# Moving the due times by which a schedule orders the work of a macaron block

## The chip, the cores and the metric

The kernel runs on one core of a Trainium2 chip. The metric is the device time of one execution in microseconds (us), taken as the median of three runs. The profile is one further execution, recorded by the hardware profiler.

## The reference

```python
def _layernorm(x, axis=-1, eps=1e-05):
    m = jnp.mean(x, axis=axis, keepdims=True)
    v = jnp.var(x, axis=axis, keepdims=True)
    return (x - m) / jnp.sqrt(v + eps)

# x is (4, 2048, 256) float32, H = 16 heads of D = 16
def _L0_attn_ref(x, W_attn, b_attn, W_proj, b_proj):
    kqv = x @ W_attn + b_attn
    q, k, v = jnp.split(kqv, 3, axis=2)           # each to (B, H, T, D)
...
    att = jnp.einsum('bhqd,bhkd->bhqk', q, k) * scale
    att = jnp.where(causal[None, None], att, -jnp.inf)
    att = jax.nn.softmax(att, axis=-1)
    y = jnp.einsum('bhqk,bhkd->bhqd', att, v)
...
    return y @ W_proj + b_proj

def _L0_ffn_ref(x, w1, b1, w2, b2):               # 256 -> 1024 -> 256
    h = jax.nn.gelu(jnp.einsum('bse,eh->bsh', x, w1) + b1, approximate=False)
    return jnp.einsum('bsh,he->bse', h, w2) + b2

x = x + 0.5 * _L0_ffn_ref(_layernorm(x), ...)
x = x + _L0_attn_ref(_layernorm(x), ...)
x = x + 0.5 * _L0_ffn_ref(_layernorm(x), ...)
```

## The kernel before

The tokens are cut into 16 blocks of 512 (four per batch row), the attention of a block into four steps of four heads, so 64 steps; each feed-forward runs in half blocks of 256 tokens. A step first makes its row maxima (pieces `M`: scores on TensorE, reduced by VectorE), then its scores once more (`S`, exponentials on ScalarE, the diagonal masked by GpSimd), and then the product with the values (`PV`). The feed-forward of other blocks (`U` up, `D` down) is woven between. One PSUM ring of seven banks is shared by all; float32 products are made of a high and a low part in three matmuls. When the program is built, `plan()` plays a list schedule over all five engines with estimated costs: a free engine takes, of the pieces whose inputs are there and for which banks are free, the one with the earliest due time. The orders and banks that come out are then emitted as fixed instruction streams, and at run time only semaphores hold them back.

Of the kernel before, what the change touches and what calls it, by code (L numbers as in the profile page):

```python
# [13 lines left out]
B, T, C = 4, 2048, 256  # L14
H, D = 16, 16
# [19 lines left out]
BANKS = 7  # L35
# [13 lines left out]
def step_of(s):  # L49
    return s // NG, s % NG, (s // NG) % NB  # L50


def kts_of(s):
    return TPB * (step_of(s)[2] + 1)


def score_width(s, kt):
    return BLK - max(0, kt - TPB * step_of(s)[2]) * P


def max_width(s, i, c):
    return BLK if c < step_of(s)[2] else P * (i + 1)
# [8 lines left out]
HALF_NO = {h: i for i, h in enumerate(HALVES)}  # L71
# [27 lines left out]
def number(items):  # L99
    return {x: i for i, x in enumerate(items)}  # L100


NORM_NO, UP_NO, M_NO, S_NO, PV_NO = map(number, (NORMS, UPS, MAXES, SCORES, VALUES))
DIAG_NO, PART_NO = number(DIAGS), number(PARTS)
# [4 lines left out]
WORK = {  # L109
    "PE": dict(T=NORMS, U=UPS, D=UPS, V=PARTS, QK=STEPS, M=MAXES, MT=STEPS, S=SCORES, PV=VALUES, YT=STEPS, YC=PARTS,  # L110
               O=PARTS),
    "ACT": dict(T=NORMS, QK=STEPS, MT=STEPS, YC=PARTS, YS=STEPS, U=UPS, S=SCORES),
    "DVE": dict(LN=NORMS, T=NORMS, C=UPS, R=HALVES, V=PARTS, QK=STEPS, M=MAXES, N=STEPS, MT=STEPS, YT=STEPS, YC=PARTS,
                O=PARTS),
    "POOL": dict(LN=NORMS, X=[(*x, t) for x in NORMS for t in range(2)], B=NORMS, C=UPS, S=DIAGS),
    "SP": dict(LOAD=BLOCKS, QH=STEPS, QK=STEPS, MT=STEPS, STORE=BLOCKS),
}
# [1 line left out]
    "PE": dict(T=0.435, U=1.4, D=1.41, V=1.4, QK=1.39, MT=0.11, YT=0.435, YC=0.435, O=1.4),  # L119
    "ACT": dict(T=0.64, QK=0.73, MT=0.31, YC=0.64, YS=0.64, U=0.99),  # L120
    "DVE": dict(LN=1.39, T=0.73, C=0.7, R=0.73, V=0.73, QK=0.79, N=0.29, MT=0.32, YT=0.84, YC=0.73, O=1.27),
    "POOL": dict(LN=1.09, X=1.27, B=1.32, C=1.37, S=0.45),
    "SP": dict(LOAD=0.6, QH=3.0, QK=1.2, MT=1.2, STORE=0.6),
}
AFTER = {"PE": 0.25, "ACT": 0.12, "DVE": 0.12, "POOL": 0.15, "SP": 2.2}
BANKS_OF = dict(T=1, U=1, V=1, QK=1, MT=1, YT=1, YC=1, O=2, M=2, S=2)
SWITCH, STALL, TABLE = 0.19, 0.05, 1.28
STAY = 1.0
STEP_COST = (22.0, 29.5, 37.5, 45.5)


def tiles_of(kind):

    return kind if kind == "PV" else "rows" if kind in ("S", "M") else "all"


def plan():
# [3 lines left out]
    for s in range(NS + 1):  # L141
        due.append(due[-1] + STEP_COST[step_of(s)[2]])

# [13 lines left out]
    def due_at(kind, x):  # L157
        if kind in ("LN", "X", "B", "T"):
            return ffn_due(0, x[1], x[2], 1.02) if x[0] == 1 else ffn_due(x[0] // 2, x[1], x[2], 0) - 6
        if kind in ("U", "C"):  # L160
            return ffn_due(*x[:3], 0.05 + 0.1 * x[3])
        if kind == "D":
            return ffn_due(*x[:3], 0.5 + 0.12 * x[3])
        if kind == "R":
            return ffn_due(*x, 1)
        if kind == "V":
            return ffn_due(0, x[0], 1, 1.2) + 4
        if kind in ("QK", "QH"):
            s = x[0]
            if s == 0:  # L170
                return -70.0
            at = due[s - 1] - LEAD - QK_LEAD
            return min(ffn_due(0, s // NG, 1, 1.2), at) if s % NG == 0 else at
        if kind == "M":
            s = x[0]
            i, of = M_AT[x]
            return due[s - 1] - LEAD + (due[s] - due[s - 1]) * i / of if s else -50.0
        if kind in ("MT", "N"):
            return due[x[0]] - LEAD
        if kind == "S":  # L180
            return due[x[0]] + (due[x[0] + 1] - due[x[0]]) * (x[1] + x[2] % 2 / 2) / kts_of(x[0])
        if kind == "PV":
            return due[x[0]] + (due[x[0] + 1] - due[x[0]]) * (x[1] + 1.2) / kts_of(x[0])
        if kind in ("YS", "YT"):
            return due[x[0] + 1] + (0.5 if kind == "YT" else 0)
        if kind in ("YC", "O"):
            return due[NG * x[0] + 2 * x[1] + 2] + (2.5 if kind == "YC" else 4.5)
        if kind == "LOAD":
            return due[NG * max(0, x[0] - 2)] - 5 if x[0] > 1 else -200.0
        return 0.0  # L190

    def cost(engine, kind, x):
        if kind in COST[engine]:
            return COST[engine][kind]
        if kind == "S":
            both = 2 if x[2] == BOTH else 1
            w = score_width(*x[:2]) * both
            return w * 0.000427 + 0.013 * both if engine == "PE" else w * 0.001667 + 0.21
        if kind == "M":
            both = 2 if x[1] == BOTH else 1  # L200
            w = max_width(x[0], *x[2:]) * both
            masked = 0.1 * both if x[3] == step_of(x[0])[2] else 0.0
            return w * 0.000427 + 0.013 * both + masked if engine == "PE" else w * 0.00208 + 0.195
        return score_width(*x) * 0.001668

    def awaited(engine, kind, x):

# [116 lines left out]

    ends, orders, banks = {}, {e: [] for e in WORK}, {}
    heads = {e: dict.fromkeys(WORK[e], 0) for e in WORK}
    free_at = dict.fromkeys(WORK, 0.0)
    bank_free = [0.0] * BANKS
    events, facts = {0.0}, {}
    table, mode = "S", ""  # L330
    never = 1e9
    left = sum(len(items) for kinds in WORK.values() for items in kinds.values())
    while left:
        now = min(events)
        events.discard(now)
        engine_list = list(WORK)
        while engine_list:
            engine = engine_list.pop(0)
            if free_at[engine] > now:
                continue  # L340
            ready = []
            for kind, items in WORK[engine].items():
                at = heads[engine][kind]
                if at == len(items):
                    continue
                item = (engine, kind, items[at])
                if item not in facts:
                    facts[item] = list(awaited(*item)), due_at(*item[1:]), cost(*item)
                needs, when, takes = facts[item]
                begin = max((ends.get(x, never) for x in needs), default=0.0)  # L350
                if begin > now:
                    if begin < never:
                        events.add(begin)
                    continue
                if engine == "ACT" and kind == "S" and table == "U" and heads["ACT"]["U"] % 4:
                    continue
                if engine == "PE":
                    when += STAY * (tiles_of(kind) != mode) - 1000 * (kind == "U" and items[at][3] > 0)
                ready.append((when, kind, items[at], takes))
            open_banks = [b for b in range(BANKS) if bank_free[b] <= now]  # L360
            kept = False
            for when, kind, x, takes in sorted(ready):
                need, place = 0, ()
                if engine == "PE":
                    need = BANKS_OF.get(kind, 1 if kind == "D" and x[3] == 0 else 0)
                    place = place_of(need, open_banks)
                    if need and (kept or place is None):
                        kept = kept or need == 2
                        continue
                break  # L370
            else:
                continue
            if need:
                banks[kind, x] = place
                for b in place:
                    bank_free[b] = never
            if engine == "PE":
                takes += SWITCH if tiles_of(kind) != mode else STALL if now > free_at["PE"] + 0.02 else 0.0
                mode = tiles_of(kind)
            if engine == "ACT" and kind in ("U", "S") and kind != table:  # L380
                takes += TABLE
                table = kind
            free_at[engine] = now + takes
            done = now + takes + (4.1 if kind == "LOAD" else AFTER[engine])
            ends[engine, kind, x] = done
            orders[engine].append((kind, x))
            heads[engine][kind] += 1
            held = ("D", (*x, 0)) if kind == "R" else (kind, x)
            last = kind if kind != "R" else "D"
            if held in banks and engine == ("ACT" if last in ("U", "S") else "DVE"):  # L390
                for b in banks[held]:
                    bank_free[b] = done
            events.update((free_at[engine], done))
            left -= 1
            engine_list = list(WORK)
# [629 lines left out]
```

## Time and profile before

| what | before |
|---|---|
| median of 3 runs | 2796.61 us (2795.61 to 2802.55) |
| the profiled execution | 2796.01 us, span 2794.3 us |
| TensorE (PE) busy | 2553.0 us, 91% |
| VectorE (DVE) busy | 1851.9 us, 66% |
| ScalarE (ACT) busy | 1614.5 us, 58% |
| GpSimd (POOL) busy | 982.3 us, 35% |
| mean granted TensorE clock | 0.98 |

The share of an engine is its busy time over the span. The waits of an engine are put down to the line whose instruction released it: L929 and L953 are TensorE's score matmuls of `M` and of `S`, L973 its product with the values, L837 its three-part products and L833 its transposes; L745 is VectorE's row maximum, L821 ScalarE's exponential, L622 GpSimd's normalization. Matmuls are pipelined, and their ends are modelled.

### The profile page before, as it was taken

The numbers are of one execution on the slowest core, as the hardware profiler recorded it, in microseconds if no ns is written. First come the engines' busy times: TensorE is split into PE (matmuls) and PEld (weight loads), VectorE is DVE, ScalarE is ACT, GpSimd is POOL, SyncE is SP. The second block draws the span as 40 slices with busy tenths as digits, with TensorE's granted clock in tenths as the row PEclk, the third lists the DMA queues.
The fourth block names the chain that finished last, engine by engine and source line by source line (L and its number), as shares of the span: only waits on it lengthen the run. The fifth ranks groups of instructions, "written<-read, shape, count | busy, mean of one in ns | idle before, by whom it ended". The sixth has DMA issues, their size and how long they took to land.

```text
span 2794.3 us, 50746 instructions
## 1 busy us (share of the span) xinstructions
PE 2553.0 (91%) x20416; PEld 1568.5 (56%) x20416; DVE 1851.9 (66%) x2412; ACT 1614.5 (58%) x2104; POOL 982.3 (35%) x1137
## 2 busy tenths in 40 slices
PE   4889999999999999998999999998999999999997
PEld 4655555444576655554567665555447665554444
DVE  5566767867357677777546677777745767677761
ACT  1336565666745566556664556656666465655674
POOL 5434243222264434123135434314215452422113
PEclk9889999999999999999999999999999999999998
DMA  2211100100111110110021111110001201101000
GB/s 74 48 36 25 38 15 13 35 17 13 40 25 42 23 39 13 24 28 13 13 51 25 40 25 28 25 28 13 18 19 40 51 17 37 23 13 29 15 2 16
DMA packets 57080, 76.02 MB, mean 27 GB/s; under 512 B 11664, under 2 KB 31760, under 8 KB 56848
## 3 DMA queue, kind: packets, MB, share of 16 engines
q1 hardware_dynamic: 56848, 72.78, 10.8%
q8 instruction: 164, 2.69, 0.4%
q14 instruction: 68, 0.56, 0.1%
HBM read 11.93 MB, written 8.39 MB: 7 GB/s over the span
## 4 chain that ended last, share of the span: by engine, by line
PE 76%; ACT 9%; DVE 8%; issue 4%; POOL 2%; DMA 1%; SPq 0%; ACTq 0%; POOLq 0%; DVEq 0%
PE ring L837 35%; PE pvb L973 16%; PE ring L953 10%; PE ring L929 10%; ACT pw L821 7%; DVE part L745 6%; PE ring L833 3%; PE ring L937 2%; POOL xn L622 1%; ACT L821 1%; POOL pw L646 1%; DMA xs<-in_L_attn_x 1%; DVE xs L777 0%; DVE xs L716 0%; ACT gel L813 0%
## 5 line engine op out<-in xcount | busy, mean ns | idle before, releaser
L745 DVE TENSOR_REDUCE part<-ring 128x2 f32<-128x1024 f32 (+3 forms) x1152 | 1309.7, 1163 | 413.8 <-PE ring L937 208.8
L821 ACT ACTIVATE pw<-ring 128x1024 f32<-128x1024 f32 (+2 forms) x1152 | 1094.5, 980 | 746.0 <-PE ring L953 740.4
L929 PE MATMUL ring<-kbuf,qring 64*128 64x512 f32 (+3 forms) x2560 | 538.4, 429 | 79.9 <-ACT pw L821 45.5
L973 PE MATMUL pvb<-pw,vall 128*17 128x512 f32 (+3 forms) x5120 | 596.7, 539 | 13.9 <-ACT pw L821 6.5
L636 POOL TENSOR_TENSOR gl<-gel,gh 128x512 fp32r<-128x512 f32 x256 | 332.8, 1308 | 750.2 <-DVE gh L708 750.2
L953 PE MATMUL ring<-qring,kbuf 64*128 64x512 f32 (+3 forms) x2560 | 515.2, 425 | 80.4 <-ACT pw L821 46.9
L646 POOL TENSOR_SCALAR_AFFINE_SELECT pw<-pw 128x256 f32<-128x256 f32 (+1 forms) x384 | 186.7, 488 | 799.1 <-ACT pw L821 797.9
L929 PEld LDWEIGHTS ring<-kbuf,qring 64*128 64x128 f32 x2560 | 244.7, 189 | 341.2 <-ACT pw L821 120.5
L953 PEld LDWEIGHTS ring<-qring,kbuf 64*128 64x128 f32 x2560 | 229.7, 186 | 367.7 <-ACT pw L821 133.7
L708 DVE CAST gh<-gel 128x512 fp32r<-128x512 f32 x256 | 151.6, 593 | 257.3 <-ACT gel L813 176.1
L837 PE MATMUL ring<-w2h,gh 128*128 128x256 f32 x1024 | 311.2, 304 | 1.8 <-DVE xs L716 1.8
L837 PE MATMUL ring<-xfh,w1h 128*128 128x256 f32 x1024 | 296.7, 290 | 6.2 <-DVE xfl L701 6.1
L813 ACT ACTIVATE gel<-ring,b1c 128x256 f32<-128x256 f32 x512 | 214.8, 472 | 151.4 <-PE ring L837 149.9
L837 PE MATMUL ring<-xfl,w1h 128*128 128x256 f32 x1024 | 290.1, 283 | 0.0
L837 PE MATMUL ring<-xfh,w1l 128*128 128x256 f32 x1024 | 289.5, 283 | 0.0
L837 PE MATMUL ring<-w2l,gh 128*128 128x256 f32 x1024 | 288.3, 282 | 0.0
L837 PE MATMUL ring<-w2h,gl 128*128 128x256 f32 x1024 | 287.7, 281 | 0.0
L622 POOL TENSOR_SCALAR xn<-xs,mv,rstd 128x256 f32<-128x256 f32 x192 | 243.5, 1273 | 11.2 <-PE ring L833 5.5
L837 PEld LDWEIGHTS ring<-w2h,gh 128*128 128x128 f32 x1024 | 193.0, 189 | 91.1 <-issue 77.6
L837 PEld LDWEIGHTS ring<-xfh,w1h 128*128 128x128 f32 x1024 | 196.6, 192 | 23.7 <-issue 9.4
L837 PEld LDWEIGHTS ring<-xfl,w1h 128*128 128x128 f32 x1024 | 196.7, 192 | 0.0
L837 PEld LDWEIGHTS ring<-xfh,w1l 128*128 128x128 f32 x1024 | 196.6, 192 | 0.0
(86 smaller groups left out, 2511.5 us busy)
## 6 DMA issues: line engine op xcount, KB each, us to landing
kbuf<-dnh SPq DMA_DIRECT2D x128, 128.0 KB
qring<-dnh SPq DMA_DIRECT2D x128, 128.0 KB
xs<-in_L_attn_x SPq DMA_DIRECT2D x16, 512.0 KB, 3.9
kbuf<-dnl SPq DMA_DIRECT2D x64, 128.0 KB
qring<-dnl SPq DMA_DIRECT2D x64, 128.0 KB
out<-xs SPq DMA_DIRECT2D x16, 512.0 KB, 2.9
vall<-in_L_ffn_w SPq DMA_DIRECT2D x2, 1024.0 KB, 6.4
qring<-mhl SPq DMA_DIRECT2D x128, 8.0 KB
```

The costliest lines, as they stand in the source:

```text
L622: nc.gpsimd.tensor_scalar(xn[:, o, t, :], xs[:, n % XS, 2 * hb + t, :], mv[:, o, t, 0:1], rstd[:, o, t:t + 1], ALU.subtract, ALU.mult).the ...
L636: nc.gpsimd.tensor_tensor(gl[:, g, :, :], gel[:, i % GSLOTS, :, :], f32(gh[:, g, :, :]), ALU.subtract).then_inc(s_gl, 1)
L646: nc.gpsimd.affine_select(out=tri, in_=tri, compare_op=ALU.is_ge, fill=0.0, base=0, pattern=[*heads, [1, P]], channel_multiplier=-1).then_ ...
L708: nc.vector.tensor_copy(gh[:, i % HSLOTS, :, :], gel[:, i % GSLOTS, :, :]).then_inc(s_gh, 1)
L745: nc.vector.tensor_reduce(row, scores, axis=AX.X, op=ALU.max).then_inc(s_max, 1)
L813: nc.scalar.activation(gel[:, i % GSLOTS, e, :], one(kind, x_)[:, e * HB:(e + 1) * HB], ACT.Gelu, bias=b1c[:, j:j + 1]).then_inc(s_gelu, 1)
L821: nc.scalar.activation(pw[:, i % PSLOTS, :, 0:w], two(kind, x_)[:, :, 0:w], ACT.Exp, scale=SCALE).then_inc(s_exp, 1)
L833: return nc.tensor.matmul(out_ap, in_ap, ident[:, :], start=True, stop=True, is_transpose=True)
L837: last = nc.tensor.matmul(out_ap, a, c, start=start and n == 0, stop=stop and n == 2)
L929: last = nc.tensor.matmul(pair[:, u, a * w:(a + 1) * w], qring[rows, s % QSLOTS, q, i * P:(i + 1) * P], kbuf[rows, PAIRS * g + q, c * BLK: ...
L953: last = nc.tensor.matmul(pair[:, u, a * w:(a + 1) * w], kbuf[rows, PAIRS * g + q, kt * P:(kt + 1) * P], qring[rows, s % QSLOTS, q, BLK - ...
L973: last = nc.tensor.matmul(pvb[32 * h:32 * h + VW, BLK - w:BLK], vall[:, kt, HG * g + h, :], pw[:, i % PSLOTS, h % 2, a:a + w], start=kt == ...
```

## The change

Each piece's due time gets an added offset from a table, one entry for each half block, part or step and kind (in tenths of a microsecond). The estimated cost of GpSimd's mask in the plan is 0.45 us for a single pair and 0.65 us for a double one, where it was 0.45 us for all; the plan's clock counts whole nanoseconds, and ties are broken by the place in the list of kinds. What is computed, the instructions and the waits that a piece carries stay; the orders of the engines and the banks of the ring come out differently. The tables are cut here to their first lines.

```diff
--- before.py
+++ after.py
@@ -119,7 +119,7 @@
     "PE": dict(T=0.435, U=1.4, D=1.41, V=1.4, QK=1.39, MT=0.11, YT=0.435, YC=0.435, O=1.4),
     "ACT": dict(T=0.64, QK=0.73, MT=0.31, YC=0.64, YS=0.64, U=0.99),
     "DVE": dict(LN=1.39, T=0.73, C=0.7, R=0.73, V=0.73, QK=0.79, N=0.29, MT=0.32, YT=0.84, YC=0.73, O=1.27),
-    "POOL": dict(LN=1.09, X=1.27, B=1.32, C=1.37, S=0.45),
+    "POOL": dict(LN=1.09, X=1.27, B=1.32, C=1.37),
     "SP": dict(LOAD=0.6, QH=3.0, QK=1.2, MT=1.2, STORE=0.6),
 }
 AFTER = {"PE": 0.25, "ACT": 0.12, "DVE": 0.12, "POOL": 0.15, "SP": 2.2}
@@ -127,6 +127,55 @@
 SWITCH, STALL, TABLE = 0.19, 0.05, 1.28
 STAY = 1.0
 STEP_COST = (22.0, 29.5, 37.5, 45.5)
+
+SHIFT = dict(
+    LN=[0, 0, 0, 59, 0, 320, 118, 748, 771, 510, 251, 475, 124, 578, 295, 568, 389, 448, 404, 525, 344, 565, 709, 538,
...
+    U=[0, 0, 412, 465, 583, 564, 587, 189, 139, 29, 474, -240, 87, 480, -209, 719, 742, 1021, 1108, 1102, 972, 766,
...
+    D=[0, 0, 327, 436, 630, 563, 563, 533, 580, 534, 532, 449, 467, 593, 513, 505, 996, 983, 887, 1057, 1048, 1002,
...
+    V=[0, 462, 526, 201, -120, 1113, 930, 1067, 1071, 1304, 1282, 1293, 1491, 1282, 1348, 1208],
+    O=[431, 847, 72, 353, 197, 382, 696, 422, 950, 1039, 809, 1037, 868, 384, 810, 544, 1314, 1362, 1371, 1055, 1450,
...
+    QK=[0, 0, 15, 585, 266, 379, 658, 535, 255, 601, 586, 371, 483, 514, 487, 535, 230, 617, 714, 1026, 960, 391,
...
+    M=[0, 335, 241, 511, 510, 622, 585, 568, 540, 536, 504, 479, 453, 467, 513, 510, 562, 523, 1025, 956, 1089, 1025,
...
+    MT=[96, 957, 261, 240, 144, 289, 87, -5, -222, -123, -120, -288, 75, -645, 563, 148, 727, 985, 1122, 935, 1078,
...
+    S=[432, 421, 524, 472, 607, 570, 569, 557, 509, 495, 472, 487, 492, 504, 470, 682, 1044, 1029, 1093, 1053, 1046,
...
+    Y=[654, 320, 417, 881, 264, 545, 538, 504, 155, 340, 431, 351, 487, 238, 479, 819, 576, 861, 664, 1072, 565, 1060,
...
+       1286, 2550])
+
+
+def shift(kind, x):
+    if kind in ("LN", "X", "B", "T"):
+        return SHIFT["LN"][NORM_NO[x[:3]]] / 10
+    if kind in ("U", "C", "D", "R"):
+        return SHIFT["U" if kind in "UC" else "D"][HALF_NO[x[:3]]] / 10
+    if kind in ("YC", "O"):
+        return SHIFT["O"][PART_NO[x[:2]]] / 10
+    group = dict(V="V", QK="QK", QH="QK", M="M", MT="MT", N="MT", S="S", PV="S", YS="Y", YT="Y").get(kind)
+    return SHIFT[group][x[0]] / 10 if group else 0.0
 
 
 def tiles_of(kind):
@@ -189,12 +238,14 @@
             return due[NG * max(0, x[0] - 2)] - 5 if x[0] > 1 else -200.0
         return 0.0
 
-    def cost(engine, kind, x):
+    def us(engine, kind, x):
         if kind in COST[engine]:
             return COST[engine][kind]
         if kind == "S":
             both = 2 if x[2] == BOTH else 1
             w = score_width(*x[:2]) * both
+            if engine == "POOL":
+                return 0.25 + 0.2 * both
             return w * 0.000427 + 0.013 * both if engine == "PE" else w * 0.001667 + 0.21
         if kind == "M":
             both = 2 if x[1] == BOTH else 1
@@ -202,6 +253,9 @@
             masked = 0.1 * both if x[3] == step_of(x[0])[2] else 0.0
             return w * 0.000427 + 0.013 * both + masked if engine == "PE" else w * 0.00208 + 0.195
         return score_width(*x) * 0.001668
+
+    def ns(time):
+        return round(1000 * time)
 
     def awaited(engine, kind, x):
 
@@ -324,11 +378,11 @@
 
     ends, orders, banks = {}, {e: [] for e in WORK}, {}
     heads = {e: dict.fromkeys(WORK[e], 0) for e in WORK}
-    free_at = dict.fromkeys(WORK, 0.0)
-    bank_free = [0.0] * BANKS
-    events, facts = {0.0}, {}
+    free_at = dict.fromkeys(WORK, 0)
+    bank_free = [0] * BANKS
+    events, facts = {0}, {}
     table, mode = "S", ""
-    never = 1e9
+    never = 10 ** 9
     left = sum(len(items) for kinds in WORK.values() for items in kinds.values())
     while left:
         now = min(events)
@@ -345,9 +399,9 @@
                     continue
                 item = (engine, kind, items[at])
                 if item not in facts:
-                    facts[item] = list(awaited(*item)), due_at(*item[1:]), cost(*item)
+                    facts[item] = list(awaited(*item)), due_at(*item[1:]) + shift(*item[1:]), ns(us(*item))
                 needs, when, takes = facts[item]
-                begin = max((ends.get(x, never) for x in needs), default=0.0)
+                begin = max((ends.get(x, never) for x in needs), default=0)
                 if begin > now:
                     if begin < never:
                         events.add(begin)
@@ -356,10 +410,10 @@
                     continue
                 if engine == "PE":
                     when += STAY * (tiles_of(kind) != mode) - 1000 * (kind == "U" and items[at][3] > 0)
-                ready.append((when, kind, items[at], takes))
+                ready.append((when, len(ready), kind, items[at], takes))
             open_banks = [b for b in range(BANKS) if bank_free[b] <= now]
             kept = False
-            for when, kind, x, takes in sorted(ready):
+            for when, order, kind, x, takes in sorted(ready):
                 need, place = 0, ()
                 if engine == "PE":
                     need = BANKS_OF.get(kind, 1 if kind == "D" and x[3] == 0 else 0)
@@ -375,13 +429,13 @@
                 for b in place:
                     bank_free[b] = never
             if engine == "PE":
-                takes += SWITCH if tiles_of(kind) != mode else STALL if now > free_at["PE"] + 0.02 else 0.0
+                takes += ns(SWITCH if tiles_of(kind) != mode else STALL if now > free_at["PE"] + 20 else 0)
                 mode = tiles_of(kind)
             if engine == "ACT" and kind in ("U", "S") and kind != table:
-                takes += TABLE
+                takes += ns(TABLE)
                 table = kind
             free_at[engine] = now + takes
-            done = now + takes + (4.1 if kind == "LOAD" else AFTER[engine])
+            done = now + takes + ns(4.1 if kind == "LOAD" else AFTER[engine])
             ends[engine, kind, x] = done
             orders[engine].append((kind, x))
             heads[engine][kind] += 1
```

## Rows read from the trace of the kernel before

**Rows 1.** Busy time, share of the span and instructions of each engine, whole run.
```profile
PE 2553.0 (91%) x20416; PEld 1568.5 (56%) x20416; DVE 1851.9 (66%) x2412; ACT 1614.5 (58%) x2104; POOL 982.3 (35%) x1137
```

**Rows 2.** Windows of first 70 and last 95 us: PE, PEld, DVE, ACT, POOL.
```profile
0.00:70.00 70.00, 29.66 (x220) 28.35 (x220) 36.17 (x83) 11.57 (x22) 41.30 (x48) 1.00 0.22 74
...
2700.00:2795.00 95.00, 74.37 (x571) 46.43 (x569) 18.19 (x34) 48.98 (x66) 26.61 (x31) 0.91 0.04 12
```

**Rows 3.** TensorE's waits: line, releaser: us in total, times, longest us.
```profile
PE ring L953 <- ACT pw L821: 46.9, 72, 0.9
PE ring L929 <- ACT pw L821: 45.5, 85, 1.1
PE ring L833 <- POOL xn L622: 42.3, 7, 31.8
PE ring L929 <- DVE part L745: 29.4, 68, 1.3
PE ring L953 <- DVE part L745: 27.8, 58, 1.1
```

More of the change, by code:

```diff
@@ L129 @@
 STEP_COST = (22.0, 29.5, 37.5, 45.5)
+SHIFT = dict(
+    LN=[0, 0, 0, 59, 0, 320, 118, 748, 771, 510, 251, 475, 124, 578, 295, 568, 389, 448, 404, 525, 344, 565, 709, 538,
[4 rows of a table added]
+    U=[0, 0, 412, 465, 583, 564, 587, 189, 139, 29, 474, -240, 87, 480, -209, 719, 742, 1021, 1108, 1102, 972, 766,
+       623, 1065, 1079, 921, 979, 500, 771, 577, 506, 568, 917, 1254, 1358, 1314, 1212, 1277, 1329, 1276, 872, 1370,
+       1055, 1370, 1400, 1452, 1389, 1483, 1089, 1014, 971, 1437, 959, 1449, 1333, 1313, 925, 1370, 1079, 1353, 1272,
+       461, 2228, 2836],
+    D=[0, 0, 327, 436, 630, 563, 563, 533, 580, 534, 532, 449, 467, 593, 513, 505, 996, 983, 887, 1057, 1048, 1002,
+       1014, 945, 976, 1057, 897, 944, 943, 1023, 1025, 1056, 1316, 1310, 1310, 1276, 1287, 1282, 1304, 1345, 1295,
+       1392, 1289, 1218, 1367, 1504, 1387, 1399, 1284, 1261, 1421, 1352, 1384, 1328, 1331, 1340, 1260, 1249, 1310,
+       1308, 1292, 4035, 2562, 4264],
+    V=[0, 462, 526, 201, -120, 1113, 930, 1067, 1071, 1304, 1282, 1293, 1491, 1282, 1348, 1208],
+    O=[431, 847, 72, 353, 197, 382, 696, 422, 950, 1039, 809, 1037, 868, 384, 810, 544, 1314, 1362, 1371, 1055, 1450,
+       894, 972, 1487, 750, 836, 1170, 1323, 1555, 1178, 545, 3202],
+    QK=[0, 0, 15, 585, 266, 379, 658, 535, 255, 601, 586, 371, 483, 514, 487, 535, 230, 617, 714, 1026, 960, 391,
+       1123, 1045, 906, 1026, 913, 902, 939, 904, 677, 854, 1009, 1116, 730, 1280, 1015, 1361, 1347, 1290, 1356, 1373,
+       1469, 1327, 1120, 1356, 1327, 1356, 1314, 1427, 1428, 1435, 956, 1499, 1428, 1413, 1452, 1408, 1330, 1279,
+       1305, 1362, 1224, 1300],
+    M=[0, 335, 241, 511, 510, 622, 585, 568, 540, 536, 504, 479, 453, 467, 513, 510, 562, 523, 1025, 956, 1089, 1025,
+       1052, 995, 986, 960, 944, 925, 918, 929, 969, 970, 1059, 1091, 1302, 1319, 1321, 1337, 1313, 1287, 1340, 1337,
+       1375, 1352, 1362, 1348, 1314, 1347, 1466, 1392, 964, 1398, 1387, 1386, 1331, 1330, 1324, 1307, 1288, 1333,
+       1326, 1301, 1263, 1229],
+    MT=[96, 957, 261, 240, 144, 289, 87, -5, -222, -123, -120, -288, 75, -645, 563, 148, 727, 985, 1122, 935, 1078,
+       1006, 634, 745, 1022, 1027, 557, 586, 863, 993, 1042, 452, 1032, 1306, 831, 1296, 1364, 929, 1343, 1448, 904,
+       1450, 1380, 690, 1398, 1369, 931, 1041, 1009, 628, 840, 1020, 1059, 1189, 929, 625, 1347, 1311, 849, 461, 1328,
+       962, 1136, 1210],
+    S=[432, 421, 524, 472, 607, 570, 569, 557, 509, 495, 472, 487, 492, 504, 470, 682, 1044, 1029, 1093, 1053, 1046,
+       1014, 992, 983, 948, 932, 925, 917, 901, 968, 984, 1136, 1333, 1329, 1305, 1307, 1272, 1285, 1335, 1332, 1322,
+       1366, 1353, 1362, 1358, 1330, 1304, 1350, 1382, 1249, 1349, 1433, 1387, 1325, 1339, 1322, 1296, 1276, 1312,
+       1282, 1269, 1240, 1219, 2524],
+    Y=[654, 320, 417, 881, 264, 545, 538, 504, 155, 340, 431, 351, 487, 238, 479, 819, 576, 861, 664, 1072, 565, 1060,
+       996, 836, 1140, 908, 720, 691, 1036, 417, 1000, 915, 1268, 1356, 908, 1300, 1195, 1308, 1385, 413, 624, 142,
+       603, 748, 565, 983, 946, 1383, 1421, 941, 1390, 973, 945, 1200, 716, 563, 1183, 1189, 1191, 740, 753, 638,
+       1286, 2550])
```

4 rows, old and new, of the table LN are left out of this document.

## The prediction

> TensorE bounds the kernel: it is busy for 2553.0 us of the 2794.3, no other engine for more than 1851.9 [rows 1]. Instructions, shapes and buffers stay, so that work should stay close to 2553.0 us, and the change can only act on the 241.3 us in which TensorE is idle.
>
> Of those, 40.3 us lie in the first 70 us, where the weights and the first layernorm come in, and 20.6 us in the last 95 us, where the last feed-forward runs alone [rows 2]. Neither is a matter of order, or hardly, and I count nothing for them. The 31.8 us wait for the first normalized block is one of these [rows 3]. That leaves 180.4 us in the middle.
>
> Of these, 149.6 us (46.9 + 45.5 + 29.4 + 27.8) are waits of the score matmuls for a bank that an exponential or a row maximum still reads: 283 short waits, 0.53 us on average and 1.1 us at most [rows 3]. This is local: VectorE has a third of the span free and ScalarE two fifths [rows 1], so a feed-forward piece put between the scores at the right place hides such a wait, and bunching them brings one. That is what due times decide. They can't remove all, as score pieces outnumber the fillers. I take a third of the 149.6 us, 50 us, and nothing else: 2796.6 - 50 is about 2745 us.
>
> The strongest way to the other side: a fixed order fitted to estimated costs meets other durations on the chip, pieces whose inputs arrive late stand in front of ready ones on three in-order engines, and the four waits grow by a third instead, to about 2845 us. Waits of about half a microsecond are of the size of such errors, which is why I don't rule it out.
>
> Predicted: 2745 us, range 2700 to 2803 us; chances 0.74 faster by over 0.3%, 0.10 within 0.3%, 0.16 slower by over 0.3%.

## The result, and the profile after

| what | before | after |
|---|---|---|
| median of four executions | 2798.9 us (2795.61 to 2802.55) | 2634.33 us (2633.19 to 2634.48) |
| ratio | 1 | 0.9411, 95% interval 0.9396 to 0.9426 |
| span of the profiled execution | 2794.3 us | 2632.8 us |
| TensorE busy, and idle | 2553.0 us, 241.3 us | 2489.6 us, 143.2 us |
| mean granted TensorE clock | 0.980 | 0.992 |

The kernel became faster by 164.6 us, 5.9%. In the changed file every line stands 54 further down: the score matmuls of `M` and `S` are L983 and L1007, the row maximum L799, the exponential L875. Part 1 of the page of the changed kernel, which answers to [rows 1]:

```profile
PE 2489.6 (95%) x20416; PEld 1553.3 (59%) x20416; DVE 1853.1 (70%) x2412; ACT 1608.1 (61%) x2102; POOL 978.3 (37%) x1137
```

TensorE runs the same 20416 matmuls, yet is counted busy 63.4 us less, and it idles 98.1 us less. The busy times of VectorE, ScalarE and GpSimd stay within 7 us. So 161.5 us of span divide into 98.1 of idle and 63.4 of "busy", and the second is the surprise.

Windows of the changed kernel, to be held against [rows 2] (columns: us, then busy time and instructions of PE, PEld, DVE, ACT, POOL, then the granted clock, the DMA share and GB/s):

```profile
0.00:70.00 70.00, 29.52 (x220) 28.21 (x220) 36.08 (x82) 11.45 (x22) 41.03 (x48) 1.00 0.22 74
70.00:2540.00 2470.00, 2382.91 (x19607) 1477.50 (x19608) 1796.32 (x2295) 1544.40 (x2011) 908.43 (x1058) 0.99 0.12 28
2540.00:2633.00 93.00, 77.14 (x591) 47.61 (x589) 20.69 (x36) 52.28 (x70) 28.88 (x33) 0.94 0.04 12
```

and the middle of the kernel before:

```profile
70.00:2700.00 2630.00, 2448.95 (x19627) 1493.71 (x19627) 1797.54 (x2297) 1553.95 (x2017) 914.36 (x1059) 0.98 0.11 27
```

The start idles for 40.5 us as it did (40.3). The last windows run past the end of the span, by 0.7 us before and 0.2 us after; within the span the end idles for 15.7 us, where it was 19.9 in a stretch 1.5 us longer. The middle is where the idle time went: 2470.0 - 2382.9 = 87.1 us, where it was 2630.0 - 2449.0 = 181.1. It went evenly: ScalarE's last copy of the attention sums of block 3 (of 0 to 15) ends 43.8 us earlier than before, that of block 7 83.8, of block 11 125.8, of block 15 162.2.

TensorE's waits in the changed kernel, the answer to [rows 3] (line, releaser: us in total, times, longest us):

```profile
PE ring L887 <- POOL xn L676: 41.7, 5, 32.2
PE ring L983 <- ACT pw L875: 24.4, 52, 1.0
PE ring L1007 <- ACT pw L875: 17.7, 40, 0.9
PE ring L1007 <- DVE part L799: 15.7, 40, 0.9
PE ring L983 <- DVE part L799: 14.3, 32, 1.0
```

The four groups of waits for a bank fell from 149.6 us in 283 waits to 72.1 us in 164; the wait for the first normalized block stands as before.

What such waits look like is best seen in one place. Two windows of 23 us in the kernel before:

```profile
160.00:183.00 23.00, 21.13 (x172) 16.86 (x170) 12.39 (x16) 6.44 (x13) 9.18 (x8) 1.00 0.39 85
184.00:207.00 23.00, 18.50 (x95) 8.65 (x95) 20.68 (x26) 5.22 (x6) 3.11 (x4) 0.50 0.06 14
```

and the same two in the changed kernel:

```profile
160.00:183.00 23.00, 22.04 (x194) 14.27 (x193) 20.05 (x24) 14.23 (x22) 6.37 (x8) 1.00 0.15 33
184.00:207.00 23.00, 23.00 (x188) 16.16 (x181) 14.70 (x21) 13.33 (x19) 6.43 (x10) 1.00 0.11 24
```

In the second window before, VectorE is busy for 20.7 of 23 us and ScalarE for 5.2; TensorE gets 95 matmuls done at a granted clock of 0.50 (1.2 GHz), against 188 at 1.00 (2.4 GHz) in the changed kernel. TensorE's groups in that window say why, first in the kernel before (busy us, mean ns | idle before and its releasers):

```profile
L929 PE MATMUL ring<-kbuf,qring 64*128 64x512 f32 (+3 forms) x36 | 12.6, 696 | 4.5 <-DVE part L745 4.4
L937 PE MATMUL ring<-behind,sel 64*128 64x128 bf16 x40 | 4.4, 319 | 0.0
L953 PE MATMUL ring<-qring,kbuf 64*128 64x512 f32 x6 | 2.4, 791 | 0.7 <-DVE part L745 0.7
L973 PE MATMUL pvb<-pw,vall 128*17 128x512 f32 x8 | 1.9, 1046 | 0.0
```

VectorE's row maxima in the same window:

```profile
L745 DVE TENSOR_REDUCE part<-ring 128x2 f32<-128x1024 f32 (+3 forms) x17 | 18.4, 1125 | 1.6 <-PE ring L937 1.5
```

then TensorE's groups in the changed kernel, the first and some of the later ones:

```profile
L891 PE MATMUL ring<-w2h,gh 128*128 128x256 f32 x16 | 4.9, 305 | 0.0
...
L1027 PE MATMUL pvb<-pw,vall 128*17 128x512 f32 x32 | 4.2, 598 | 0.0
L891 PE MATMUL ring<-xfh,w1h 128*128 128x256 f32 x15 | 4.2, 280 | 0.0
...
L1007 PE MATMUL ring<-qring,kbuf 64*128 64x512 f32 (+2 forms) x18 | 3.7, 420 | 0.0
L983 PE MATMUL ring<-kbuf,qring 64*128 64x512 f32 (+1 forms) x18 | 3.6, 406 | 0.0
```

Before, the row maxima of a step come in one bunch, so TensorE walks at VectorE's pace. In the changed kernel the same 23 us hold both feed-forward products, the value products and fewer maxima, and there is no wait at all. The bunch in the order of time, kernel before:

```profile
181.68 0.50 PE L929 MATMUL ring<-kbuf,qring 64*128 64x512 f32 x2 [0.32 <-DVE part L745]
182.81 0.50 PE L929 MATMUL ring<-kbuf,qring 64*128 64x512 f32 x2 [0.63 <-DVE part L745]
183.94 0.69 PE L929 MATMUL ring<-kbuf,qring 64*128 64x384 f32 x2 [0.63 <-DVE part L745]
...
185.07 0.69 PE L929 MATMUL ring<-kbuf,qring 64*128 64x384 f32 x2 [0.20 <-DVE part L745]
...
185.94 0.80 PE L929 MATMUL ring<-kbuf,qring 64*128 64x512 f32 x2
187.06 0.79 PE L929 MATMUL ring<-kbuf,qring 64*128 64x512 f32 x2 [0.32 <-DVE part L745]
188.19 0.80 PE L929 MATMUL ring<-kbuf,qring 64*128 64x512 f32 x2 [0.34 <-DVE part L745]
```

The pieces start every 1.13 us, at 181.68, 182.81, 183.94, 185.07, then 187.06, 188.19 (the one at 185.94, which follows the two pieces with 384 columns, comes 0.87 us after the last of them): the pace of the maximum, as VectorE starts one in 1.13 us there, back to back. At about 184 us the clock falls to 0.50, a pair of the same shape is drawn as 0.79 us where it was 0.50, and the idle time before it shrinks from 0.63 to 0.33. The pace does not change. Part of a wait is thus booked as busy time, and "idle" undercounts what waiting costs.

From the spacing of matmul starts in both traces the 63.4 us of busy time can be divided. Take for each pair of successive matmul shapes the median spacing in its run, without waits and at full clock. Matmuls in half-clock stretches were busy 53.7 us longer than that before and 20.7 after (33.0 us less); matmuls followed by a wait of 30 ns or more, whose end nothing overlaps, 55.2 us longer before (433 waits) and 37.8 after (287), 17.4 us less; 13.0 us remain.

The "plan", the list schedule that makes the orders, ends on its own clock at 2832.1 us for the kernel before and at 2671.4 for the changed one. Its 160.7 us are close to the chip's 164.6. In it TensorE's gaps between pieces shrink from 399.3 to 251.3 us, and changes between the three kinds of work that it tells apart on TensorE (score products, value products, all others) go from 2005 to 1960.

### The profile page after: what moved, and what is told of

Same layout as the page of the kernel before. It is cut to its first block, busy times and chain, and to the rows that moved or that the text cites. A ratio compares the mean times of both kernels' runs of the same rounds, so it can differ in the third digit from the quotient of the medians.

```text
span 2632.8 us, 50738 instructions
## 1 busy us (share of the span) xinstructions
PE 2489.6 (95%) x20416; PEld 1553.3 (59%) x20416; DVE 1853.1 (70%) x2412; ACT 1608.1 (61%) x2102; POOL 978.3 (37%) x1137
## 4 chain that ended last, share of the span: by engine, by line
PE 84%; DVE 5%; ACT 5%; issue 3%; POOL 1%; DMA 0%; SPq 0%; ACTq 0%; POOLq 0%; DVEq 0%
PE ring L891 36%; PE pvb L1027 18%; PE ring L983 12%; PE ring L1007 12%; ACT pw L875 5%; DVE part L799 4%; PE ring L887 4%; PE ring L991 2%; POOL xn L676 0%; DMA b2b<-in_L_ffn_b 0%; ACT L875 0%; ACT gel L867 0%; POOL gl L690 0%; POOL pw L700 0%; DVE xs L831 0%
## 5 line engine op out<-in xcount | busy, mean ns | idle before, releaser
L799 DVE TENSOR_REDUCE part<-ring 128x2 f32<-128x1024 f32 (+3 forms) x1152 | 1304.5, 1161 | 334.7 <-PE ring L983 166.5
L875 ACT ACTIVATE pw<-ring 128x1024 f32<-128x1024 f32 (+2 forms) x1152 | 1092.8, 979 | 639.4 <-PE ring L1007 631.0
L983 PE MATMUL ring<-kbuf,qring 64*128 64x512 f32 (+3 forms) x2560 | 524.1, 421 | 42.5 <-ACT pw L875 24.4
L1007 PE MATMUL ring<-qring,kbuf 64*128 64x512 f32 (+3 forms) x2560 | 504.4, 419 | 37.9 <-ACT pw L875 17.7
L983 PEld LDWEIGHTS ring<-kbuf,qring 64*128 64x128 f32 x2560 | 240.4, 186 | 313.8 <-ACT pw L875 121.3
L1007 PEld LDWEIGHTS ring<-qring,kbuf 64*128 64x128 f32 x2560 | 228.0, 185 | 320.1 <-ACT pw L875 119.6
L762 DVE CAST gh<-gel 128x512 fp32r<-128x512 f32 x256 | 160.4, 631 | 209.8 <-ACT gel L867 147.7
L676 POOL TENSOR_SCALAR xn<-xs,mv,rstd 128x256 f32<-128x256 f32 x192 | 238.0, 1245 | 5.3
```

The costliest lines, as they stand in the source:

```text
L676: nc.gpsimd.tensor_scalar(xn[:, o, t, :], xs[:, n % XS, 2 * hb + t, :], mv[:, o, t, 0:1], rstd[:, o, t:t + 1], ALU.subtract, ALU.mult).the ...
L762: nc.vector.tensor_copy(gh[:, i % HSLOTS, :, :], gel[:, i % GSLOTS, :, :]).then_inc(s_gh, 1)
L799: nc.vector.tensor_reduce(row, scores, axis=AX.X, op=ALU.max).then_inc(s_max, 1)
L875: nc.scalar.activation(pw[:, i % PSLOTS, :, 0:w], two(kind, x_)[:, :, 0:w], ACT.Exp, scale=SCALE).then_inc(s_exp, 1)
L983: last = nc.tensor.matmul(pair[:, u, a * w:(a + 1) * w], qring[rows, s % QSLOTS, q, i * P:(i + 1) * P], kbuf[rows, PAIRS * g + q, c * BLK: ...
L1007: last = nc.tensor.matmul(pair[:, u, a * w:(a + 1) * w], kbuf[rows, PAIRS * g + q, kt * P:(kt + 1) * P], qring[rows, s % QSLOTS, q, BLK - ...
```

## The experiments

**The old order with short reads.** In the kernel before, exponentials and row maxima read a quarter of their columns (the double pieces likewise); the columns of `pw` that are not written any more are set to 1.0 once, at the start. Nothing changes on TensorE.

```diff
-CONSTS = 7
+CONSTS = 8
...
+            nc.gpsimd.memset(pflat[:, KC * 3 * C:], 1.0).then_inc(s_const, 1)
...
-                    row, scores = part[:, s % 2, 4 * p + i:16:8, c], two(kind, x_)[:, :, 0:w]
+                    row, scores = part[:, s % 2, 4 * p + i:16:8, c], two(kind, x_)[:, :, 0:w // 4]
...
-                    nc.scalar.activation(pw[:, i % PSLOTS, :, 0:w], two(kind, x_)[:, :, 0:w],
+                    nc.scalar.activation(pw[:, i % PSLOTS, :, 0:w // 4], two(kind, x_)[:, :, 0:w // 4],
```

> The kernel before with its orders untouched, but each exponential and each row maximum reads only the first quarter of its columns (three quarters of the softmax's exponentials and of the maxima are left out; TensorE does all its work in the old order). Theory (the time lay in short waits of score matmuls for banks that are still read): the four groups of such waits fall from 149.6 us to under 40, TensorE's idle time from 241 to about 120 us, its busy time from 2553 to about 2500, as in the changed kernel, since a hidden wait also hides the end of the matmul before it and spares half-clock stretches; the kernel takes about 2610 us, no more than the changed kernel. Rival (the new order itself makes TensorE's work cheaper, by other neighbours and fewer changes between kinds of work, 63 us of the gain): busy time stays within 15 us of 2553 and the kernel takes 2660 to 2690 us.

Measured: 2607.37 us, ratio to the kernel before 0.9321 (0.9307 to 0.9335). Part 1 of its page:

```profile
PE 2478.7 (95%) x20416; PEld 1545.2 (59%) x20416; DVE 1025.2 (39%) x2412; ACT 943.6 (36%) x2104; POOL 979.2 (38%) x1138
```

and TensorE's waits (lines one further down than before):

```profile
PE ring L834 <- POOL xn L623: 49.4, 17, 32.8
PE ring L954 <- ACT pw L822: 15.4, 49, 0.9
PE ring L930 <- ACT pw L822: 12.9, 24, 0.7
PE pvb L974 <- POOL pw L647: 7.3, 14, 1.1
...
PE ring L930 <- DVE part L746: 4.3, 13, 0.6
...
PE ring L954 <- DVE part L746: 1.9, 6, 0.5
```

The four groups are down to 34.5 us, idle time is 127.9, and busy time fell by 74.3 us although TensorE runs the old order. The mean granted clock is 0.990. The rival wanted busy time to stay within 15 us of 2553. So waits cost busy time as well as idle time.

**The new order with short reads.** The same edit in the changed kernel.

> The changed kernel with the same cut: exponentials and row maxima read a quarter of their columns. Theory (waits for banks): little is left to win here, 72 us of such waits and their tail, so about 2550 us, and the gap between the two orders, 164 us with full reads, shrinks to 60 us or less. Rival (the order makes the work itself cheaper): the gap between the two orders stays at 63 us of busy time or more, and most of the difference of 164 us remains.

Measured: 2515.83 us, ratio to the kernel before 0.8996 (0.8981 to 0.9011). Part 1, and TensorE's waits:

```profile
PE 2433.7 (97%) x20416; PEld 1534.7 (61%) x20416; DVE 1021.2 (41%) x2412; ACT 943.6 (38%) x2102; POOL 979.2 (39%) x1138
```

```profile
PE ring L888 <- POOL xn L677: 42.5, 7, 31.9
...
PE ring L984 <- ACT pw L876: 5.7, 15, 0.9
PE ring L1008 <- ACT pw L876: 4.2, 16, 0.4
...
PE pvb L1028 <- POOL pw L701: 1.9, 4, 1.1
...
PE ring L984 <- DVE part L800: 1.0, 5, 0.3
```

The gap between the two orders shrank from 164.6 to 91.5 us, not to 60 or less as the theory had it. Of the spans' 93.2 us, idle time makes 48.2 (127.9 against 79.7) and busy time 45.0. By the same division as above, half-clock stretches hold 20.9 us of the 45.0 (excess 25.6 against 4.7, mean clock 0.990 against 0.997), ends of matmuls at waits 17.7 (28.6 at 201 waits against 10.9 at 109). So it is waits again, but not those for banks alone: the four groups fell from 34.5 us to 10.9 between these two runs, which is half of the 48.2 us of idle time. Short reads don't end them all, as an exponential still takes 0.37 us and a maximum 0.41. The other half are waits for other things, among them the normalized blocks (49.4 and 42.5 us) and the masked exponentials (7.3 and 1.9 us), which the new order hides better too. The share of the rival can be estimated beside it: give each matmul the median spacing of its pair of shapes in these two runs together, and the old order sums to 2072.4 us, the new one to 2060.5. By this estimate the order makes TensorE's work itself cheaper by some 12 us, not 63.

**Tables in whole microseconds.**

```diff
+SHIFT = {name: [10 * round(x / 10) for x in row] for name, row in SHIFT.items()}
```

> The changed kernel with every table entry rounded to a whole microsecond (an entry moves by 0.5 us at most). Theory A (the tables are a fine fit: the gain lies in which of two pieces, due within a microsecond of each other, goes first): nearly all is lost; the plan's own clock, played with these tables, ends at 2805.5 us where it ended at 2832.1 for the kernel before and at 2671.4 for the changed one, so about 2770 us on the chip, with the waits for banks back at 120 us or more. Theory B (the gain lies in the coarse moves of the tables, by tens of microseconds, which spread the feed-forward work better over the steps): rounding leaves them alone, and the time stays under 2660 us.

Measured: 2750.56 us (2746.15 to 2757.24), ratio to the kernel before 0.9834 (0.9815 to 0.9853). Part 1, and TensorE's waits:

```profile
PE 2524.4 (92%) x20416; PEld 1561.1 (57%) x20416; DVE 1865.7 (68%) x2412; ACT 1609.3 (59%) x2102; POOL 977.7 (36%) x1137
```

```profile
PE ring L985 <- ACT pw L877: 41.6, 83, 1.0
...
PE ring L1009 <- ACT pw L877: 36.5, 64, 1.0
PE ring L1009 <- DVE part L801: 30.8, 59, 1.3
PE ring L985 <- DVE part L801: 26.6, 45, 1.4
```

Of 164.6 us 48 remain, 20 more than theory A had. The four groups are back at 135.5 us. Entries moved by half a microsecond at most undo most of the gain, so most of it does not lie in the coarse moves of tens of microseconds alone; the 48 us are what these and the other edits keep. The plan's own end, 2805.5 us, promised 26.6 us of them.

**No tables.** The estimate for the mask, whole nanoseconds and the order of ties alone.

```diff
+SHIFT = {name: [0] * len(row) for name, row in SHIFT.items()}
```

> The changed kernel with all table entries zero; the new estimate for the mask, the whole nanoseconds and the order of ties stay. If the tables are what matters: the plan's own clock ends at 2831.7 us against 2832.1, so 2796 us on the chip, within 10 us of the kernel before. If the mask's estimate carries a part of the gain: 2760 us or less.

Measured: 2788.99 us, ratio to the kernel before 0.997 (0.9958 to 0.9982): about 9 us, 5 to 12 by the interval, come without the tables, where the plan's own end promised less than half a microsecond. The tables are what matters.

## Why the prediction was right in kind and wrong in size

**The main cause.** The new order has TensorE do other work while ScalarE or VectorE still reads a PSUM bank that the next score matmul needs. The four kinds of such waits (either score matmul, for an exponential or for a row maximum) fell from 149.6 to 72.1 us, all idle time from 241.3 to 143.2 us, and the busy time, in which a part of the cost of waits is booked, from 2553.0 to 2489.6. That such waits cost busy time too, without any cheaper work, a run of the old order with unchanged TensorE instructions shows: when exponentials and maxima read a quarter of their columns, the four kinds of waits fell to 34.5 us, busy time by 74.3 us, and the kernel took 2607.4 us instead of 2798.1. Cheaper work is a small part: by an estimate from the median spacing of each pair of successive matmul shapes, the new order saves some 12 us by other neighbours. The places in PSUM changed together with the order, and no run tried the two apart.

**"TensorE bounds the kernel": right.** It is busy for 95% of the new span, VectorE for 70%.

**"The work should stay close to 2553.0 us, and the change can only act on the 241.3 us of idle time": wrong, and the step that failed first.** It put 63.4 us out of reach that the change did save. The profile draws a matmul from start to end. In a stream the end of one overlaps the next (feed-forward matmuls drawn as 0.28 us start 0.12 us apart), before a wait it does not, and at half clock it is drawn longer (0.79 us for 0.50). By the spacing of starts, 33.0 us of the 63.4 were half-clock stretches, 17.4 ends of matmuls at waits, and 13.0 are not attributed. The mean granted clock rose from 0.980 to 0.992; the trace's record of it holds 0.50 and 1.00 alone, 109 us of 0.50 before and 42 after. Before the longest stretch, 23.9 us from 183.9, TensorE had been waiting for one maximum after another. The 33.0 us are not a price of the clock by itself: in that stretch the pieces went on every 1.13 us, full clock or half, because VectorE set the pace. What the half clock cost alone stays open. An estimate comes from four executions of one and the same program, the changed kernel with its tables rounded to whole microseconds: from the quickest to the longest of them the granted clock went from 0.988 to 0.981, which is about 39 us more at half clock, and the time from 2746.15 to 2757.24 us, 11 us. At that rate the 67 us less at half clock would be worth about 19 of the 164.6 us.

The Trainium skill, "TensorE: Matmul & The Clock Gate", section "Step-by-step: what each phase is for", says that the drain of one matmul overlaps the next in a stream and that an isolated matmul can't hide it. This case agrees in kind: 55.2 us over 433 waits are 127 ns each, by matmul ends that the profile models. The section "Single matmul latency" puts the drain near 175 ns; this case's number is used here.

**"A third of the 149.6 us, 50 us, and nothing else": the mis-sized term.** It took a third of the short waits for a bank, and no other idle time. Of those waits 77.5 us went, half; the other waits in the middle gave about 16 us, the end of the run 4. With the 63.4 us of busy time that makes the 161.5 us by which the span shrank, where 50 were forecast. The reason given, that score pieces outnumber the fillers, was no bound: at 184 to 207 us, 23 us of bunched maxima became 23 us without a wait, with feed-forward and value products between the maxima. Two readings were slightly off, and nothing hangs on them: the longest such wait took 1.3 us, not 1.1, and the middle idled for 181.1 us, not 180.4.

**"Nothing from the start, hardly anything from the end": right.** The first 70 us idle 40.5 us as against 40.3, the end 15.7 as against 19.9.

**The other side, orders fitted to estimated costs that wait more on the chip, about 2845 us: it did not come.** The schedule's own clock promised 160.7 us (2832.1 to 2671.4) and the chip gave 164.6. In the one test of other durations the order kept its lead: with exponentials and maxima cut to about 0.4 us on average, where they take 1.0 and 1.2, it took 2515.8 us and the old order 2607.4.

## What to carry to other kernels

Read the idle time of a TensorE that bounds a kernel as the lower limit of what its waits cost: the stretches at half clock, and the ends of matmuls before each wait, stand in the busy column (here 33.0 and 17.4 us of the 161.5 gained). To see what waits cost in all, shorten the work of the engine that is waited for and leave the order alone.

Where a fixed order comes out of a list schedule, the choice between two ready pieces due within a microsecond can be worth several per cent (here 116 us of 2634). A search may use the schedule's own end as its measure if that has followed the chip, but for the rank more than for the size: it promised 160.7 us where the chip gave 164.6, yet 26.6 where tables in whole microseconds gave 48, and less than half a microsecond where tables of zeros gave 9.

## What was not expected of the hardware

The pace of a bunch of score matmuls held through a fall of the granted clock from 1.00 to 0.50: starts every 1.13 us on both sides, with a pair drawn as 0.50 and then as 0.79 us. A busy share read in such a stretch says nothing of how near TensorE is to its limit: in that window it was busy 18.5 of 23 us with 95 matmuls, half of the 188 that it did in the changed kernel's window.

The table of due times is far touchier than the execution. Moving entries by at most 0.5 us, before the order is made, cost 116 us (2634.3 to 2750.6). Four executions of the finished order lie within 1.3 us (2633.19 to 2634.48), and four of the order from the rounded tables within 11.1 us (2746.15 to 2757.24).
